# Two gathered columns per chunk taken by ScalarE instead of one, with the addresses computed in a block, and VectorE taking one of them in every third chunk of layer 2

## The chip, the cores and the metric

The kernel runs on one core of one Trainium2 chip. The metric is the device time of one execution in microseconds. The median of three timed runs of the kernel before is 7896.71 us (7891.11 to 7897.71).

## The reference, cut to what matters

A graph network with N = 12500 nodes of 96 features, E = 400000 edges and 32 features per edge. First h = relu(layernorm(x)). Then two layers of the same kind, the second on the output of the first:

```
msg = h[src] @ W_msg + edge_attr @ W_edge          # one row of 96 per edge
agg = segment_max(msg, dst)                        # 0 where a node has no edge
h   = leaky_relu(agg + h @ W_root + b)
```

and the result is x plus the output of the second layer. The edges come sorted by dst; src is random, so h[src] (or h @ W_msg, gathered by src) is a gather of 400000 rows of 384 bytes per layer.

## The kernel before, in words

Every phase is written by hand for each engine, with semaphores; there is no planner, and each engine runs its instructions in the order of the code.

**Phases.** norm_pass makes h, its transposed copy `feat_t` (96 partitions x 12500 nodes, float32, in SBUF, 4 bytes per node and partition) and the table h @ W_msg in DRAM (`msg_table[0]`). Then come the edges of layer 1, the node pass `mid` (which makes `feat_t` and `msg_table[1]` of layer 2), the edges of layer 2, and the node pass `fin`.

**Edges.** Partition p owns 3125 consecutive edges. They are taken in 125 chunks (CHUNKS) of T = 25 columns; a column is 128 edges, one per partition. Buffers form a ring of three slots (RING); chunk k uses slot c = k % 3. The main loop over i handles three chunks per turn.

**One chunk, by engine, before the change.**
- SyncE (`ids_loads`, `attr_loads`, `edge_store`) loads the 25 x 128 src numbers (`ids`), once more the src numbers of the last column on one partition (`picks`), and the edge features, and stores the chunk three back.
- GpSimd (`gather_edges`, L386) issues one indirect DMA per column for the first TG = 24 columns: 128 rows of `msg_table` into `rows`.
- ScalarE (`edge_pass`, `pick`) makes the 25th column without a DMA. `act.load` (L702) brings 32 node numbers (BATCH) from `picks` into registers. Then, per node number, the address in `feat_t` is computed from the register (L704) and one column of `feat_t`, 96 partitions x 1 element, is copied into `pick_t` (L705). A column of 128 edges takes 4 batches. Two of them stand ahead of, and two behind, the copies that bring the turned edge features from PSUM to SBUF (L724, L726, L727) and the copy of the segment penalties (L721).
- TensorE transposes the edge features (L520), in layer 1 counts dst with a histogram of 25 matmuls (L507), waits for all gathers of the chunk (L530), and then makes the messages in 7 groups of up to 4 columns (QUADS), in 4 PSUM banks: edge features times W_edge (L540), plus the gathered rows by an identity matmul (L543), and in the last group, which is the 25th column alone, plus `pick_t` times W_msg (L548), for which it waits on `picked` (L547).
- VectorE takes a running maximum along the columns (L958), 25 instructions per chunk, each freeing a part of a bank; in layer 1 it also makes the one-hot rows for the histogram (L935, L938).

What orders the engines: `picked` (TensorE waits for ScalarE), `copied` and `turned` (transposes and their copies), `msg_ready` (7 per chunk: frees the slots of `rows`, `pick_t` and `attr_t` three chunks later), `columns` (VectorE frees banks and the slots of `run` and `pen`), `gathered`, `picks_loaded`, `ids_loaded`, `attr_loaded`, `stored` (DMAs).

The two lines around which the change turns, of `pick`:

```
node = act.snap(ids_of[n], min_val=0, max_val=N - 1)
ins = act.copy(pick_t[:, c, at + n:at + n + 1], feat_t[0:D, bass.ds(node, 1)])
```

Of the kernel before, what the change touches and what calls it, by code (L numbers as in the profile page):

```python
# [20 lines left out]

# [8 lines left out]
I32 = mybir.dt.int32  # L30
# [3 lines left out]
P = 128  # L34
N, D = 12500, 96
E, DE = 400000, 32
# [25 lines left out]
LAST = LEFT - 1  # L62
PICKED = 1
TG = T - PICKED
BATCH = 32
# [30 lines left out]
def build(nc, x, src, dst, edge_attr, w_msg, w_edge, w_root, bias, out):  # L96
    with ExitStack() as ctx:  # L97
# [54 lines left out]
        feat_by_tile = feat_t[:, :].rearrange("d (p n) -> d n p", n=NODES)  # L152
        picks = sb("picks", [1, RING, PICKED * P], I32)
        pick_t = sb("pick_t", [D, RING, PICKED * P])
        end_ids = sb("end_ids", [P, NR, GT], I32)
# [60 lines left out]
        class EdgePhase:  # L216

            def __init__(s, name):
                s.attr_loaded, s.ids_loaded = sems(name + "_attr_loaded", RING), sems(name + "_ids_loaded", RING)
                s.picks_loaded, s.picked = sems(name + "_picks_loaded", RING), sem(name + "_picked")  # L220
# [31 lines left out]
        fin = NodePhase("fin", gathers=True, tables=False)  # L252
        edges = [EdgePhase("edge0"), EdgePhase("edge1")]

# [4 lines left out]
        def _(sp):  # L259
# [16 lines left out]
            def ids_loads(ph, i, c):  # L276

                k = RING * i + c
                wait_slot(sp, ph.gathered[c], 16 * TG * i)
                sp.dma_start(ids[:, c, :], src_chunks[:, k, :]).then_inc(ph.ids_loaded[c], 16)  # L280

                wait_slot(sp, ph.picked, k - RING + 1)
                with nc.allow_non_contiguous_dma(reason="one column of src on one partition"):
                    sp.dma_start(picks[:, c, :].rearrange("o (a p) -> o a p", p=P),
                                 src_columns[bass.ds(k, 1), TG:T, :]).then_inc(ph.picks_loaded[c], 16)

# [58 lines left out]
        def _(pool):  # L345
# [28 lines left out]
            def gather_edges(ph, table, tables_stored):  # L374
# [4 lines left out]
                def step(i, slots=RING, last=False):  # L379
                    for c in range(slots):  # L380
# [55 lines left out]
        def _(pe):  # L436
# [73 lines left out]

            def edge_pass(ph, layer):
                def step(i, slots=RING, last=False):
                    for c in range(slots):
                        k = RING * i + c

                        pe.wait_ge(ph.attr_loaded[c], 16 * (i + 1))
                        wait_slot(pe, ph.copied, 3 * k)
                        for g, (t, n) in enumerate(QUADS):
                            into = turn_a if g < 4 else turn_b
                            tr = pe.transpose(into[0:n * DE, (g % 4) * P:(g % 4 + 1) * P],  # L520
                                              attr[:, c, t * DE:(t + n) * DE], ident[:, :])
                            if g in (3, NQ - 1):
                                tr.then_inc(ph.turned, 1)
# [4 lines left out]
                        one_by_one = last and c == LAST  # L528
                        if not one_by_one:
                            pe.wait_ge(ph.gathered[c], 16 * TG * (i + 1))  # L530
                        for g, (t, n) in enumerate(QUADS):
                            if one_by_one and layer == 0 and g == HISTOGRAM_LAST:
                                histogram(k)
                            rest = max(0, min(n, TG - t))
                            if one_by_one and rest:
# [6 lines left out]
                            if rest:  # L542
                                mm = pe.matmul(to[:, 0:rest * D], ident[:, :], rows[:, c, t * D:(t + rest) * D],  # L543
                                               start=False, stop=True)
                            for u in range(max(t, TG), t + n):
                                if u == TG:
                                    pe.wait_ge(ph.picked, k + 1)  # L547
                                mm = pe.matmul(to[:, (u - t) * D:(u - t + 1) * D],  # L548
                                               pick_t[:, c, (u - TG) * P:(u - TG + 1) * P], w_msgs[layer][:, :],
                                               start=False, stop=True)  # L550
                            mm.then_inc(ph.msg_ready, 1)

                step(0)
                with pe.Fori(1, FULL) as i:
# [40 lines left out]
        def _(act):  # L595
# [100 lines left out]

            ids_of = [act.alloc_register(f"pick{n}") for n in range(BATCH)]

            def pick(ph, c, first, last):

                for at in range(first, last, BATCH):
                    act.load(ids_of, picks[0:1, c, at:at + BATCH])  # L702
                    for n in range(BATCH):
                        node = act.snap(ids_of[n], min_val=0, max_val=N - 1)  # L704
                        ins = act.copy(pick_t[:, c, at + n:at + n + 1], feat_t[0:D, bass.ds(node, 1)])  # L705
                return ins

            def edge_pass(ph, turned, setup=None):
                def step(i, slots=RING):
                    for c in range(slots):  # L710
                        k = RING * i + c

                        wait_slot(act, ph.msg_ready, NQ * (k - RING + 1))
                        act.wait_ge(ph.picks_loaded[c], 16 * (i + 1))
                        apart(act)
                        pick(ph, c, 0, PICKED * P // 2)
                        if setup is not None and isinstance(k, int) and k == 0:
                            setup()
# [4 lines left out]
                        act.wait_ge(ph.turned, 2 * k + 1)  # L723
                        act.copy(attr_t[:, c, 0:4 * P], turn_a[:, 0:4 * P]).then_inc(ph.copied, 1)  # L724
                        act.wait_ge(ph.turned, 2 * k + 2)
                        act.copy(attr_t[:, c, 4 * P:(NQ - 1) * P], turn_b[:, 0:(NQ - 5) * P]).then_inc(ph.copied, 1)  # L726
                        act.copy(attr_t[0:DE, c, (NQ - 1) * P:NQ * P], turn_b[0:DE, (NQ - 5) * P:(NQ - 4) * P]  # L727
                                 ).then_inc(ph.copied, 1)
# [6 lines left out]
                step(FULL, LEFT)  # L735

# [12 lines left out]
        def _(dve):  # L749
# [174 lines left out]
            def edge_pass(ph, layer):  # L924
# [7 lines left out]
                def one_hots(k):  # L932
# [8 lines left out]
                    ).then_inc(hot_made, 1)  # L941

                def step(i, slots=RING, last=False):
                    for c in range(slots):
# [17 lines left out]
                        if layer == 0:  # L962
                            dve.wait_ge(hist_done, k + 1)
                            dve.tensor_tensor(hist[:, :], hist[:, :], spare_bank[0:NP, 0:NODES], ALU.add
                                              ).then_inc(hist_added, 1)

                step(0)
                if layer == 0:
# [14 lines left out]
            def count_ends():  # L983
# [10 lines left out]
                own(dve.tensor_tensor(ends[:, :], ends[:, :], some[:, :], ALU.mult))  # L994

            norm_pass()
            prepare_edges()
# [33 lines left out]
```

## Time and profile before

| | |
|---|---|
| median of the timed runs | 7896.71 us |
| the profiled execution's own time | 7905.36 us |
| its span, first to last instruction | 7903.6 us |
| busy: TensorE, VectorE, ScalarE, GpSimd | 3542.4, 2892.3, 3685.2, 5913.8 us |
| mean granted TensorE clock | 0.67 |

Busy time is the time in which an engine had an instruction in execution, overlaps counted once. Instructions that only the engine's sequencer handles (register arithmetic, loads into registers, waits, the issue of a DMA) are not busy time; the idle time that they leave is put down as "issue". In the profile the engines are called PE (TensorE), DVE (VectorE), ACT (ScalarE), POOL (GpSimd) and SP (SyncE); a q behind the name (ACTq) means an instruction of the sequencer. L and a number is a line of the kernel before.

### The profile page before, as it was taken

What the parts mean: (1) busy time and instruction counts of PE and PEld (TensorE: products, weight loads), DVE (VectorE), ACT (ScalarE), POOL (GpSimd) and SP (SyncE); (2) the same over time, 40 slices, a digit from 0 to 9 for tenths busy, and PEclk for the clock granted to TensorE, in tenths of its full rate; (3) what the DMA queues carried; (4) which work ended last, traced back from release to release, by engine and by line L of the source; (5) the groups of instructions that cost most, each with busy time, mean ns of one, the idle gap of its engine ahead of it and who ended that gap; (6) DMA issues with size and microseconds to landing.
All of it is one profiled execution on the core that took longest, in us unless ns stands there. A gap on an engine that the chain in (4) does not pass through costs nothing. (4 is left out here: it accounts for less than half of the span.)

```text
span 7903.6 us, 123956 instructions
## 1 busy us (share of the span) xinstructions
PE 3542.4 (45%) x12882; PEld 2268.6 (29%) x12882; DVE 2892.3 (37%) x7095; ACT 3685.2 (47%) x33142; POOL 5913.8 (75%) x6254
## 2 busy tenths in 40 slices
PE   5454444544445444444644344343433434343343
PEld 4333333333333333333532222222222222222223
DVE  5544444444444444444322222222222222222222
ACT  4444444444444444444344444444444444444441
POOL 6777777777777777777777777777777777777776
PEclk9666666666666666666666666666666666666665
DMA  3333333333333333333323333333333333333333
GB/s 106 96 99 92 97 93 97 96 94 98 93 97 92 97 99 93 97 92 97 85 81 97 92 98 92 96 92 97 99 92 96 92 97 96 93 98 92 96 90 103
DMA packets 359316, 750.36 MB, mean 95 GB/s; under 512 B 182440, under 2 KB 195196, under 8 KB 326716
## 3 DMA queue, kind: packets, MB, share of 16 engines
q0 software_dynamic: 198528, 305.34, 17.6%
q1 hardware_dynamic: 150448, 422.60, 15.3%
q10 hardware_dynamic: 9612, 16.35, 0.7%
q14 instruction: 714, 5.85, 0.2%
q8 instruction: 14, 0.23, 0.0%
HBM read 422.02 MB, written 321.80 MB: 94 GB/s over the span
## 5 line engine op out<-in xcount | busy, mean ns | idle before, releaser
L386 POOL DMA_INDIRECT rows<-msg_table,ids x6000 | 5686.0, 948 | 1855.4 <-issue 1842.0
L705 ACT COPY pick_t<-feat_t 96x1 f32 x32000 | 3310.9, 191 | 2171.5 <-issue 2171.5
L958 DVE SCALAR_TENSOR_TENSOR run<-run,pen,bank 128x96 f32<-128x96 f32 x6250 | 1968.2, 315 | 4737.7 <-PE bank L543 4383.5
L540 PE MATMUL bank<-w_blocks,attr_t 128*128 128x384 f32 (+1 forms) x3500 | 1691.8, 571 | 3305.0 <-DMA rows<-msg_table,ids 3223.3
L540 PEld LDWEIGHTS bank<-w_blocks,attr_t 128*128 128x128 f32 (+1 forms) x3500 | 768.9, 234 | 3950.3 <-issue 3522.6
L543 PE MATMUL bank<-rows,ident 128*128 128x384 f32 x3000 | 1457.9, 573 | 0.0
L724 ACT COPY attr_t<-turn_a 128x512 f32<-128x512 f32 x250 | 146.5, 586 | 1724.6 <-PE turn_a L520 1724.6
L543 PEld LDWEIGHTS bank<-rows,ident 128*128 128x128 f32 x3000 | 695.7, 232 | 556.6 <-issue 286.2
L507 PE MATMUL spare_bank<-hot 128*125 128x100 bf16 x3125 | 362.8, 308 | 885.2 <-DVE hot L938 885.2
L507 PEld LDWEIGHTS spare_bank<-hot 128*125 128x125 bf16 x3125 | 342.6, 228 | 921.1 <-DVE hot L938 920.7
L935 DVE TENSOR_TENSOR hot<-iota_bank,node_p 128x3125 bf16<-128x3125 f32 x125 | 426.6, 3413 | 10.4 <-issue 10.3
L938 DVE TENSOR_TENSOR hot<-iota_bank,node_j 128x2500 bf16<-128x2500 f32 x125 | 344.0, 2752 | 0.0
L418 POOL DMA_INDIRECT node_in<-run_rows,end_ids x200 | 193.5, 968 | 65.9 <-issue 54.3
L520 PE MATMUL turn_a<-ident,attr 128*128 128x128 f32 x1000 | 151.6, 273 | 1.1 <-ACT msg_out L648 0.7
L473 PE MATMUL bank<-w_root,feat_t 97*125 97x96 f32 x400 | 100.3, 436 | 78.4 <-DVE node_in L837 78.4
L520 PE MATMUL turn_b<-ident,attr 128*128 128x128 f32 x750 | 123.4, 274 | 0.0
L520 PEld LDWEIGHTS turn_a<-ident,attr 128*128 128x128 f32 x1000 | 118.8, 148 | 1.6 <-ACT msg_out L648 0.9
L473 PEld LDWEIGHTS bank<-w_root,feat_t 97*125 97x125 f32 x400 | 95.2, 325 | 82.8 <-DVE node_in L837 82.7
L548 PE MATMUL bank<-w_msg,pick_t 96*128 96x96 f32 x500 | 115.4, 312 | 0.0
L462 PE MATMUL bank<-w_msg,feat_t 96*125 96x96 f32 x400 | 98.8, 433 | 1.4 <-ACT feat_t L638 1.4
L837 DVE TENSOR_TENSOR node_in<-node_in,bank 125x480 f32<-125x480 f32 x40 | 26.2, 654 | 199.1 <-DMA node_in<-run_rows,end_ids 199.1
L462 PEld LDWEIGHTS bank<-w_msg,feat_t 96*125 96x125 f32 x400 | 95.6, 326 | 2.6 <-issue 2.1
(96 smaller groups left out, 751.2 us busy)
## 6 DMA issues: line engine op xcount, KB each, us to landing
run_rows<-run SPq DMA_DIRECT2D x248, 1200.0 KB, 4.5
attr<-in_edge_attr SPq DMA_DIRECT2D x250, 400.0 KB, 3.3
rows<-msg_table,ids POOLq DMA_INDIRECT x6000, 2.5
msg_table<-msg_out ACTq DMA_DIRECT2D x40, 234.4 KB
out<-msg_out ACTq DMA_DIRECT2D x20, 234.4 KB
rows<-in_x SPq DMA_DIRECT2D x20, 210.0 KB
msg_out<-in_x SPq DMA_DIRECT2D x20, 210.0 KB
ids<-in_src SPq DMA_DIRECT2D x250, 12.5 KB, 1.7
```

The costliest lines, as they stand in the source:

```text
L386: pool.indirect_dma_start(out=rows[:, c, t * D:(t + 1) * D], out_offset=None, in_=table, in_offset=bass.IndirectOffsetOnAxis(ap=ids[:, c, ...
L418: pool.indirect_dma_start(out=node_in[:, b, j * D:(j + 1) * D], out_offset=None, in_=run_rows, in_offset=bass.IndirectOffsetOnAxis(ap=end_ ...
L462: mm = pe.matmul(bank[b % 2][0:NP, j * D:(j + 1) * D], feat_by_tile[0:D, GT * q + j, :], w_msgs[layer][:, :], start=True, stop=True)
L473: mm = pe.matmul(to[0:NP, j * D:(j + 1) * D], feat_by_tile[:, GT * q + j, :], w_roots[layer][:, :], start=True, stop=True)
L507: mm = pe.matmul(spare_bank[0:NP, 0:NODES], hot_p[:, t, :], hot_j[:, t, :], start=(t == 0), stop=(t == T - 1))
L520: tr = pe.transpose(into[0:n * DE, (g % 4) * P:(g % 4 + 1) * P], attr[:, c, t * DE:(t + n) * DE], ident[:, :])
L540: pe.matmul(to, attr_t[0:n * DE, c, g * P:(g + 1) * P], w_blocks[layer][0:n * DE, 0:n * D], start=True, stop=False)
L543: mm = pe.matmul(to[:, 0:rest * D], ident[:, :], rows[:, c, t * D:(t + rest) * D], start=False, stop=True)
L705: ins = act.copy(pick_t[:, c, at + n:at + n + 1], feat_t[0:D, bass.ds(node, 1)])
L935: dve.tensor_tensor(hot_p, iota_bank[:, 0:NP].unsqueeze(1).to_broadcast([P, T, NP]), node_p[:, bass.ds(T * k, T)].unsqueeze(2).to_broadcas ...
L938: dve.tensor_tensor(hot_j, iota_bank[:, 0:NODES].unsqueeze(1).to_broadcast([P, T, NODES]), node_j[:, bass.ds(T * k, T)].unsqueeze(2).to_br ...
L958: dve.scalar_tensor_tensor(out=run[:, c, t * D:(t + 1) * D], in0=was, scalar=pen[:, c, t:t + 1], in1=bank[BANK_OF[g]][:, s * D:(s + 1) * D ...
```

## The change

ScalarE takes two columns of every chunk (BY_ACT), and GpSimd gathers 23. In layer 2, in the chunks of slot 1, ScalarE takes one column and VectorE the other (BY_DVE). The column's node numbers are still loaded in batches of 32; all 32 addresses of a batch are now lowered ahead of its 32 copies, into registers of the batch's own, and `donate` lets the loaded register stand for the number without a move into another. TensorE transposes the edge features of chunk k + 1 before the matmuls of chunk k, and ScalarE copies them out (`attr_out`) behind the picks of chunk k. The wait `setup` (for the constants) goes ahead of the first chunk. The semaphore `picked` becomes two, and `turns` counts how many chunks up to (i, c) raise each.

```diff
-PICKED = 1
-TG = T - PICKED
+BY_ACT = [[2, 2, 2], [2, 1, 2]]
+BY_DVE = [[0, 0, 0], [0, 1, 0]]
...
+def turns(columns, i, c):
+    each = [int(n > 0) for n in columns]
+    return sum(each) * i + sum(each[:c + 1])
...
+                s.tg = [T - a - d for a, d in zip(s.by_act, s.by_dve)]
...
             def ids_loads(ph, i, c):
-                wait_slot(sp, ph.gathered[c], 16 * TG * i)
+                wait_slot(sp, ph.gathered[c], 16 * ph.tg[c] * i)
...
-                wait_slot(sp, ph.picked, k - RING + 1)
...
+                if ph.by_act[c]:
+                    wait_slot(sp, ph.picked_by_act, turns(ph.by_act, i - 1, c))
+                if ph.by_dve[c]:
+                    wait_slot(sp, ph.picked_by_dve, turns(ph.by_dve, i - 1, c))
...
-                        for t in range(TG):
+                        for t in range(ph.tg[c]):
                             pool.indirect_dma_start(
...
                         k = RING * i + c
+                        if not (last and c == LAST):
+                            turn_attr(*((i, c + 1) if c + 1 < RING else (i + 1, 0)))
                         if layer == 0 and not (last and c == LAST):
                             histogram(k)
...
+                            for u in range(max(t, tg), t + n):
+                                if u == tg and ph.by_act[c]:
+                                    pe.wait_ge(ph.picked_by_act, turns(ph.by_act, i, c))
+                                if u == tg + ph.by_act[c]:
+                                    pe.wait_ge(ph.picked_by_dve, turns(ph.by_dve, i, c))
...
-            def pick(ph, c, first, last):
+            def pick(c, first, last):
                 for at in range(first, last, BATCH):
+                    batch = next(batches)
+                    ids_of = [act.alloc_register(f"pick{batch}_{n}") for n in range(BATCH)]
                     act.load(ids_of, picks[0:1, c, at:at + BATCH])
-                    for n in range(BATCH):
-                        node = act.snap(ids_of[n], min_val=0, max_val=N - 1)
-                        ins = act.copy(pick_t[:, c, at + n:at + n + 1], feat_t[0:D, bass.ds(node, 1)])
+                    nodes = [act.snap(r, donate=True, min_val=0, max_val=N - 1) for r in ids_of]
+                    picked = [feat_t[0:D, bass.ds(node, 1)] for node in nodes]
+                    for column in picked:
+                        act.lower_ap(column)
+                    for n, column in enumerate(picked):
+                        ins = act.copy(pick_t[:, c, at + n:at + n + 1], column)
                 return ins
...
+                def attr_out(k, c):
+                    wait_slot(act, ph.msg_ready, NQ * (k - RING + 1))
+                    act.wait_ge(ph.turned, 2 * k + 1)
+                    act.copy(attr_t[:, c, 0:4 * P], turn_a[:, 0:4 * P]).then_inc(ph.copied, 1)
...
-                        pick(ph, c, 0, PICKED * P // 2)
...
+                        if ph.by_act[c]:
+                            wait_slot(act, ph.msg_ready, NQ * (k - RING + 1))
+                            act.wait_ge(ph.picks_loaded[c], 16 * (i + 1))
+                            apart(act)
+                            pick(c, 0, ph.by_act[c] * P).then_inc(ph.picked_by_act, 1)
+                        if not (last and c == LAST):
+                            attr_out(k + 1, (c + 1) % RING)
...
-                        pick(ph, c, PICKED * P // 2, PICKED * P).then_inc(ph.picked, 1)
...
                 act.wait_ge(turned, NT * NG)
+                if setup is not None:
+                    setup()
+                attr_out(0, 0)
...
# VectorE, edge_pass: pick as ScalarE's, with dve.tensor_copy; in step, ahead of the first column:
+                            if t == 0 and ph.by_dve[c]:
+                                dve.wait_ge(ph.picks_loaded[c], 16 * (i + 1))
+                                apart(dve)
+                                pick(c, ph.by_act[c] * P, (T - ph.tg[c]) * P).then_inc(ph.picked_by_dve, 1)
```

## Rows read from the trace of the kernel before

**Rows 1.** The page: header, busy time by engine, chain that ended last.
```profile
span 7903.6 us, 123956 instructions
...
PE 3542.4 (45%) x12882; PEld 2268.6 (29%) x12882; DVE 2892.3 (37%) x7095; ACT 3685.2 (47%) x33142; POOL 5913.8 (75%) x6254
...
DMA 1%; POOL 1%; issue 0%; DVE 0%; POOLq 0%; DVEq 0%
```

**Rows 2.** Busy time in 3000 us of each layer's edges.
```profile
core 0: us, PE busy (x) PEld busy (x) DVE busy (x) ACT busy (x) POOL busy (x), PEclk, DMA share, GB/s
500.00:3500.00 3000.00, 1464.85 (x6000) 954.05 (x6000) 1404.35 (x2800) 1441.60 (x13181) 2268.52 (x2400) 0.67 0.34 95
4500.00:7500.00 3000.00, 1177.61 (x3500) 681.49 (x3500) 787.34 (x2500) 1442.37 (x13190) 2268.57 (x2400) 0.67 0.34 95
```

**Rows 3.** Waits of GpSimd, 500 to 3500 us: waiter, waited for, us, times, longest.
```profile
POOL rows L386 <- issue: 731.8, 2400, 0.3
```

**Rows 4.** GpSimd's timeline: start, us, engine, line, operation, idle before.
```profile
2001.21 0.94 POOL L386 DMA_INDIRECT rows<-msg_table,ids  x1 [0.31 <-issue]
2002.46 0.95 POOL L386 DMA_INDIRECT rows<-msg_table,ids  x1 [0.30 <-issue]
```

**Rows 5.** ScalarE by line, 500 to 3500 us: count, busy, mean ns, idle before.
```profile
L705 ACT COPY pick_t<-feat_t 96x1 f32 x12781 | 1322.5, 191 | 868.1 <-issue 868.1
L724 ACT COPY attr_t<-turn_a 128x512 f32<-128x512 f32 x100 | 58.6, 586 | 689.0 <-PE turn_a L520 689.0
L721 ACT COPY pen<-penalty 128x25 f32 x100 | 21.3, 213 | 0.5
```

**Rows 6.** ScalarE's timeline over about one chunk of layer 1.
```profile
2004.86 3.27 ACT L705 COPY pick_t<-feat_t 96x1 f32 x32 [1.90 <-issue]
2010.21 0.39 ACT L705 COPY pick_t<-feat_t 96x1 f32 x3 [2.09 <-issue]
2010.79 2.96 ACT L705 COPY pick_t<-feat_t 96x1 f32 x29 [0.19 <-issue]
2015.64 3.27 ACT L705 COPY pick_t<-feat_t 96x1 f32 x32 [1.89 <-issue]
2018.92 0.21 ACT L721 COPY pen<-penalty 128x25 f32 x1
2027.09 0.59 ACT L724 COPY attr_t<-turn_a 128x512 f32<-128x512 f32 x1 [7.96 <-PE turn_a L520]
2027.57 0.38 ACT L726 COPY attr_t<-turn_b 128x256 f32<-128x256 f32 x1
2027.84 0.25 ACT L727 COPY attr_t<-turn_b 32x128 f32<-32x128 f32 x1
```

**Rows 7.** The picks' lines: count, ns min/median/max, first and last start (ACTq: sequencer).
```profile
L702 ACTq TENSOR_LOAD <-picks x1000: 1938/1961/3443, 93.6 to 7740.6; - x167
...
L704 ACTq FUSED_REGOPS  x32000: 44/44/56, 95.8 to 7745.6; - x199
...
L705 ACT COPY pick_t<-feat_t x32000: 187/191/194, 95.9 to 7745.7; 96x1 f32 x199
```

**Rows 8.** VectorE's timeline: small instructions without a wait between them.
```profile
21.58 0.43 DVE L782 BATCH_NORM_AGGREGATE moments<-stats 125x2 f32<-125x6 f32 x5
```

**Rows 9.** Waits of VectorE, 4500 to 7500 us.
```profile
DVE run L958 <- PE bank L543: 2007.6, 195, 21.4
DVE run L958 <- ACT pen L721: 126.6, 6, 21.2
```

**Rows 10.** VectorE's only long write to SBUF beside the gathers, and GpSimd's timeline there.
```profile
L969 DVE MEMSET feat_t<- x1: 10475/10475/10475, 199.3 to 199.3; 1x12500 f32 x1
...
205.29 0.95 POOL L386 DMA_INDIRECT rows<-msg_table,ids  x1 [0.30 <-issue]
206.55 0.95 POOL L386 DMA_INDIRECT rows<-msg_table,ids  x1 [0.30 <-issue]
```

**Rows 11.** The page: matmuls on the picked column.
```profile
L548 PE MATMUL bank<-w_msg,pick_t 96*128 96x96 f32 x500 | 115.4, 312 | 0.0
```

**Rows 12.** Waits of SyncE, 500 to 3500 us.
```profile
SPq L280 <- DMA rows<-msg_table,ids: 1671.4, 100, 18.3
```

More of the change, by code:

```diff
@@ L20 @@
 from contextlib import ExitStack
+import itertools
 import numpy as np
@@ L62 @@
 LAST = LEFT - 1
-PICKED = 1
-TG = T - PICKED
+BY_ACT = [[2, 2, 2], [2, 1, 2]]
+BY_DVE = [[0, 0, 0], [0, 1, 0]]
+MOST = max(a + d for l in range(2) for a, d in zip(BY_ACT[l], BY_DVE[l]))
 BATCH = 32
@@ L152, in build @@
         feat_by_tile = feat_t[:, :].rearrange("d (p n) -> d n p", n=NODES)
-        picks = sb("picks", [1, RING, PICKED * P], I32)
-        pick_t = sb("pick_t", [D, RING, PICKED * P])
+        picks = sb("picks", [1, RING, MOST * P], I32)
+        pick_t = sb("pick_t", [D, RING, MOST * P])
         end_ids = sb("end_ids", [P, NR, GT], I32)
@@ L511, in edge_pass, with turn_attr @@
             def edge_pass(ph, layer):
+                def turn_attr(i, c):
+                    k = RING * i + c
+                    pe.wait_ge(ph.attr_loaded[c], 16 * (i + 1))
+                    wait_slot(pe, ph.copied, 3 * k)
+                    for g, (t, n) in enumerate(QUADS):
+                        into = turn_a if g < 4 else turn_b
+                        tr = pe.transpose(into[0:n * DE, (g % 4) * P:(g % 4 + 1) * P],
+                                          attr[:, c, t * DE:(t + n) * DE], ident[:, :])
+                        if g in (3, NQ - 1):
+                            tr.then_inc(ph.turned, 1)
                 def step(i, slots=RING, last=False):
@@ L533, in step @@
                                 histogram(k)
-                            rest = max(0, min(n, TG - t))
+                            rest = max(0, min(n, tg - t))
                             if one_by_one and rest:
@@ L543, in step @@
                                 mm = pe.matmul(to[:, 0:rest * D], ident[:, :], rows[:, c, t * D:(t + rest) * D],
[L544 to L547, printed above, removed]
+                                               start=False, stop=(t + n <= tg))
+                            for u in range(max(t, tg), t + n):
[3 more added lines that the diff above has]
+                                    pe.wait_ge(ph.picked_by_dve, turns(ph.by_dve, i, c))
                                 mm = pe.matmul(to[:, (u - t) * D:(u - t + 1) * D],
-                                               pick_t[:, c, (u - TG) * P:(u - TG + 1) * P], w_msgs[layer][:, :],
-                                               start=False, stop=True)
+                                               pick_t[:, c, (u - tg) * P:(u - tg + 1) * P], w_msgs[layer][:, :],
+                                               start=False, stop=(u == t + n - 1))
                             mm.then_inc(ph.msg_ready, 1)
+                turn_attr(0, 0)
                 step(0)
@@ L706, in pick @@
                 return ins
             def edge_pass(ph, turned, setup=None):
-                def step(i, slots=RING):
+                def attr_out(k, c):
+                    wait_slot(act, ph.msg_ready, NQ * (k - RING + 1))
+                    act.wait_ge(ph.turned, 2 * k + 1)
+                    act.copy(attr_t[:, c, 0:4 * P], turn_a[:, 0:4 * P]).then_inc(ph.copied, 1)
+                    act.wait_ge(ph.turned, 2 * k + 2)
+                    act.copy(attr_t[:, c, 4 * P:(NQ - 1) * P], turn_b[:, 0:(NQ - 5) * P]).then_inc(ph.copied, 1)
+                    act.copy(attr_t[0:DE, c, (NQ - 1) * P:NQ * P], turn_b[0:DE, (NQ - 5) * P:(NQ - 4) * P]
+                             ).then_inc(ph.copied, 1)
@@ L710, in step @@
+                def step(i, slots=RING, last=False):
                     for c in range(slots):
                         k = RING * i + c
-                        wait_slot(act, ph.msg_ready, NQ * (k - RING + 1))
-                        act.wait_ge(ph.picks_loaded[c], 16 * (i + 1))
-                        apart(act)
-                        pick(ph, c, 0, PICKED * P // 2)
-                        if setup is not None and isinstance(k, int) and k == 0:
-                            setup()
                         wait_slot(act, ph.columns, T * (k - RING + 1))
@@ L721, in step @@
                         act.copy(pen[:, c, :], penalty[:, bass.ds(T * k, T)]).then_inc(ph.pen_ready, 1)
[L723 to L728, printed above, removed]
@@ L941, in one_hots, with pick @@
                     ).then_inc(hot_made, 1)
+                def pick(c, first, last):
+                    for at in range(first, last, BATCH):
+                        batch = next(batches)
+                        ids_of = [dve.alloc_register(f"dve_pick{batch}_{n}") for n in range(BATCH)]
+                        dve.load(ids_of, picks[0:1, c, at:at + BATCH])
+                        nodes = [dve.snap(r, donate=True, min_val=0, max_val=N - 1) for r in ids_of]
+                        picked = [feat_t[0:D, bass.ds(node, 1)] for node in nodes]
+                        for column in picked:
+                            dve.lower_ap(column)
+                        for n, column in enumerate(picked):
+                            ins = dve.tensor_copy(pick_t[:, c, at + n:at + n + 1], column)
+                    return ins
                 def step(i, slots=RING, last=False):
@@ L965, in step @@
                                               ).then_inc(hist_added, 1)
+                dve.wait_ge((norm if layer == 0 else mid).copied, NT * NG)
                 step(0)
@@ L994, in count_ends @@
                 own(dve.tensor_tensor(ends[:, :], ends[:, :], some[:, :], ALU.mult))
+            batches = itertools.count()
             norm_pass()
```

29 lines of the change are left out of this document (12 added, 17 removed).

## The prediction

> **What bounds the kernel now.** I began at the page, and its chain of waits is no help: the shares it lists add up to a few per cent, so it lost its thread [rows 1]. The busy shares name GpSimd first, at 75%, but 75% over stages says little. So I took stretches of 3000 us in each layer's edge pass [rows 2]: both hold 2400 gathers, 24 per chunk, so 100 chunks, 30.0 us each, the same with and without the histogram. There GpSimd waits for nothing but itself: 2400 gaps of 0.3 us, all "issue" [rows 3], and a gather starts every 1.25 us [rows 4]. 24 x 1.25 = 30.0: the number of gathers sets the chunk, and a chunk with 23 would take 28.75 us.
>
> ScalarE is next. Per chunk it waits 6.9 us for the turned edge features (689.0 us in 100 chunks [rows 5]), so its own work is 23.1 us. Of that, picks: busy 1322.5 + issue 868.1 us for 12781 copies, which is 399.4 batches of 32, so 5.48 us per batch and 21.9 us per column. The rest, 1.2 us, is the penalty copy (0.21) and the three copies from PSUM (27.09 to 28.09) [rows 6]. So ScalarE has 6.9 us to spare, and a second column at today's price wants 21.9.
>
> **The change part by part.**
>
> *GpSimd, one gather fewer.* 250 gathers of 1.25 us go: 313 us, if GpSimd stays the bound.
>
> *ScalarE, a second column.* All turns on the price of a batch. Today's, in parts: a load of 32 registers, 1.96 us [rows 7], nothing of it under copies: a run of 32 takes 3.27 us and the gap behind it is 1.9 [rows 6]. Copies start 0.099 us apart ((3.27 - 0.19)/31), though one lasts 0.191: they overlap. In those 0.099 us the sequencer spends 0.044 on the address [rows 7], which leaves 0.055 for the copy. So 1.96 + 32 x 0.099 = 5.13, and 0.35 of stalls (a run broken by 0.19 us [rows 6], and dispatch) makes 5.48.
>
> After the change the same work stands in another order: load, 32 addresses, 32 copies.
> - Load: 1.96, the same 32 numbers.
> - Addresses: the sequencer still has to do them, now where no copy runs beside. Between 0 (if several pack into one instruction) and 32 x 0.044 = 1.41. Of three register operations each (move, times 4, plus base) `donate` drops the move: I take two thirds, 0.94.
> - Copies: between 0.055 (only the sequencer's rest) and 0.099 apart. The nearest row of small instructions with nothing between them is VectorE's, 5 in 0.43 us, 0.086 each at most [rows 8]. I take the middle, 0.077: 2.46 us.
> - What the new order hides: without an address between them, copies can pile up ahead of the engine, and the next load start while they run. The trace shows none of this; it is worth between nothing and the whole load. I take the 0.35 of stalls and 0.5 of the load.
>
> Sum: 1.96 + 0.94 + 2.46 + 0.35 - 0.85 = 4.86 us. Eight batches and 1.2 make 40.1 us per chunk of layer 1, against 28.75 for GpSimd: ScalarE becomes the bound, by far.
>
> The Trainium skill, "Advanced Engine Details and Errata", Engine Queue Depths, gives ScalarE a queue of 8 on trn2; no row here shows its depth. By it eight copies, 0.62 us, would be hidden instead of 0.85; a batch 5.09 us and the time about 10,020.
>
> *VectorE takes one in layer 2.* In 42 of 125 chunks ScalarE has 4 batches instead of 8, on average 6.66: 6.66 x 4.86 + 1.2 = 33.6 us per chunk, still above 28.75. VectorE's own batches, bounded by ScalarE's load and rows 8: 1.96 + 0.94 to 1.41 + 32 x 0.086 = 5.7 to 6.1 us, some 24 us in one chunk of three. It idles 2134 of 3000 us there [rows 9], 64 us in three chunks of 30. Behind the picks on VectorE stand the chunk's 25 running maxima, so TensorE waits for banks and finishes that chunk some us later. `rows`, `pick_t` and `attr_t` have three slots, so GpSimd and ScalarE do not notice: 0, and if that cover failed, at most the 24 us in 42 chunks, 1.0 ms.
>
> *What else moves.* TensorE transposes a chunk earlier and gets one more small product per chunk, 115.4/250 = 0.46 us [rows 11]; it is busy under half of the time [rows 2]: 0. Copying features out a chunk early removes ScalarE's 6.9 us wait: it then works without a pause, which the 40.1 assumes. SyncE's new waits concern picks of three chunks back, and stand behind its wait for that chunk's gathers, 16.7 us a chunk [rows 12]; the attribute load and the store behind them start as before: 0. The first picks, which began at 93.6 us [rows 7], wait for the constants now: once, under one chunk, left out.
>
> *Sum.* Edges: 125 x (40.1 + 33.6) = 9,213 us. The rest of the span: 7903.6 - 250 x 30.0 = 403.6. Together 9,617. The profiled execution's own time is 1.8 us above its span and 8.7 above the median of the runs: 9,610.
>
> **The rivals.** Each is the same sum with another price.
>
> *A, faster: the load vanishes under the copies.* If the copies pile up deep enough for load and addresses to run beneath them, a batch costs what the engine's run costs, 3.27, a chunk 27.4, and GpSimd bounds again: 250 x 28.75 + 403.6 - 6.9 = 7,584. The point from which it decides: faster below 3.76 us per batch (layer 1 at 31.25, layer 2 at 28.75, together 2 x 30.0), the full gain below 3.44. For it: copies overlap already, and 0.055 is left of their pitch; 1.96 + 32 x 0.055 = 3.72, addresses free, gives 7,861. Against it: today no part of a load lies under a copy.
>
> *B, slower still: a batch keeps its price.* Reordering takes no work away, and what it hides is only assumed: 5.48 us gives 125 x (45.0 + 37.7) + 397 = 10,740. For it: the copies' pitch may be the engine's own, and then the addresses only move into the gap.
>
> *C, VectorE's copies hold up GpSimd.* If a copy in SBUF locks GpSimd out of making descriptors for its 0.15 us, 42 x 128 copies cost 806 us, and where A holds the time is 8,390; where ScalarE bounds, it hides. Against it: a long write of VectorE to SBUF left the 1.25 us alone [rows 10], though that was a memset. This is the "DVE blocks DMA" trap of the Trainium skill ("SBUF — State Buffer", SBUF: two separate sides); by its "VectorE: DVE Perf Modes", What auto-detection actually checks, the mode behind it asks for a dimension to split, and one element per partition has none.
>
> *D, the change does not do what it says:* the addresses are computed ahead and again at each copy. 1.96 + 1.41 + 3.17 + 0.35 = 6.89, time 13,300.
>
> **How the numbers follow.** Forecast (4.1 to 5.2 us per batch: 8,250 to 10,230) 0.45; B 0.27; A 0.19; C 0.03; D 0.03; a batch at 3.76, so no change, 0.03. Within 0.2% is what a measurement of this kernel can tell from no change. Faster 0.19, same 0.03, slower 0.78. The range takes in B and reaches into A's nearer half: 7,800 to 10,950; outside lie the deep end of A and D. Forecast's own range beside it: 8,250 to 10,230.
>
> **What would show it.** Right: gathers no longer 1.25 us apart throughout, GpSimd waiting for `msg_ready` at each chunk's start; ScalarE without its wait for the transposes; TensorE waiting for `pick_t`; 58,624 picked copies on ScalarE, 5,376 on VectorE, 5,750 gathers; chunks of some 40 us in layer 1 and 34 in layer 2. The price of a batch is read from its run and gap: copies closer than 0.099 us, and a gap longer than 1.9 by the addresses. Wrong: runs and gaps adding to under 3.76 us, or loads that start while copies still run for a microsecond and more. C would show as gathers longer than 0.95 us in the slot-1 chunks of layer 2.

## The result, and the profile after

The changed kernel takes 10,436 us (median of 4 runs) against 7,896 (median of 4): 1.322 times as long, 95% interval 1.320 to 1.324. The forecast was 9,610 with a range of 7,800 to 10,950: the side and the new bound were right, the size was 826 us short, and the result lies above the forecast's own narrower range (8,250 to 10,230) and nearer to rival B's 10,740.

The page of the kernel after: header, busy time by engine, shares of the chain of waits by engine and by line, then four groups (busy time and mean of one | idle time before them and its releaser).

```profile
span 10435.4 us, 147836 instructions
...
PE 3680.5 (35%) x13382; PEld 2502.2 (24%) x13382; DVE 3228.3 (31%) x12471; ACT 5949.3 (57%) x59766; POOL 5667.2 (54%) x6004
...
ACT 54%; issue 25%; ACTq 17%; POOL 1%; PE 1%; DVE 1%; DMA 0%; DVEq 0%; POOLq 0%; SPq 0%
...
L735 ACT COPY pick_t<-feat_t 96x1 f32 x58624 | 5611.2, 187 | 4053.8 <-issue 4032.6
L402 POOL DMA_INDIRECT rows<-msg_table,ids x5750 | 5436.7, 946 | 4462.8 <-PE bank L572 2701.7
...
L572 PE MATMUL bank<-w_msg,pick_t 96*128 96x96 f32 x1000 | 346.1, 447 | 5185.5 <-ACT pick_t L735 5185.5
...
L991 DVE COPY pick_t<-feat_t 96x1 f32 x5376 | 340.3, 140 | 566.6 <-issue 566.6
```

Unlike before [rows 1], the chain can be followed: it is ScalarE's (ACT), its sequencer's (ACTq: loads and addresses) and the "issue" between its copies (idle time with nothing that the profile shows to wait for), 96% together. GpSimd fell from 75% busy to 54%: its gathers still last 946 ns, but they now wait for the product on the picked columns, and that product for ScalarE. The same in waits (waiter, waited for, us, times, longest). GpSimd's from 500 to 3500 us, where all 2400 gaps of before were its own [rows 3]:

```profile
POOL rows L402 <- PE bank L572: 1048.5, 69, 16.6
POOL rows L402 <- issue: 462.0, 1516, 0.3
```
TensorE's in the same stretch, once in each of 69 chunks:
```profile
PE bank L572 <- ACT pick_t L735: 1580.8, 69, 24.9
```
SyncE's waits were for the gathers before [rows 12]; SyncE now follows ScalarE too:
```profile
SPq L300 <- ACT pick_t L735: 2736.6, 69, 40.8
```

ScalarE by line in the same 3000 us (beside [rows 5]):

```profile
L735 ACT COPY pick_t<-feat_t 96x1 f32 x17608 | 1685.4, 187 | 1217.2 <-issue 1217.2
L743 ACT COPY attr_t<-turn_a 128x512 f32<-128x512 f32 x69 | 39.6, 574 | 0.0
```
Its timeline around the start of a chunk (beside [rows 6]; idle time before in brackets):
```profile
2024.00 3.06 ACT L735 COPY pick_t<-feat_t 96x1 f32 x32 [2.29 <-issue]
2029.09 3.06 ACT L735 COPY pick_t<-feat_t 96x1 f32 x32 [2.02 <-issue]
2032.06 0.57 ACT L743 COPY attr_t<-turn_a 128x512 f32<-128x512 f32 x1
...
2032.96 0.21 ACT L754 COPY pen<-penalty 128x25 f32 x1
2034.70 3.06 ACT L735 COPY pick_t<-feat_t 96x1 f32 x32 [1.54 <-issue]
2041.65 3.06 ACT L735 COPY pick_t<-feat_t 96x1 f32 x32 [3.88 <-issue]
```

17608 copies are 550.25 batches, so 2902.6 us of copies and gaps (1685.4 + 1217.2) are 5.28 us per batch, against 5.48 before, 4.86 forecast and the 3.76 below which the change would have been faster. The regular batch is shorter: runs start 5.09 us apart (2024.00, 2029.09), a run of 3.06 and a gap of 2.02. The wait for the turned features is gone, as forecast. Chunks last 43.6 us in layer 1 (from one penalty copy to the next, mean) and 42.9, 22.7 and 44.1 by slot in layer 2, mean 36.5; forecast 40.1 and 33.6.

ScalarE's sequencer, its loads (count, ns min/median/max, first and last start; compare [rows 7]):

```profile
L729 ACTq TENSOR_LOAD <-picks x1832: 1951/1967/4333, 115.6 to 10266.6; - x184
```
And its address instructions:
```profile
L733 ACTq FUSED_REGOPS  x20152: 61/74/88, 117.8 to 10269.6; - x200
```

Instruction by instruction, one regular batch reads: a load begins 0.90 us before the last copy of the batch ahead starts, with ten copies still to start, and takes 1.97. Eleven register instructions follow 0.101 apart, three addresses in each. The first copy starts 1.14 us after the load's end, and 31 more follow 0.0926 us apart, 2.87 us in all. 1.97 + 1.14 + 2.87 - 0.90 = 5.08.

### The profile page after: what moved, and what is told of

It is laid out like the page before. It is cut to its first block, busy times and chain, and to the rows that moved or that the text cites. A ratio compares the mean times of both kernels' runs of the same rounds, so it can differ in the third digit from the quotient of the medians.

```text
span 10435.4 us, 147836 instructions
## 1 busy us (share of the span) xinstructions
PE 3680.5 (35%) x13382; PEld 2502.2 (24%) x13382; DVE 3228.3 (31%) x12471; ACT 5949.3 (57%) x59766; POOL 5667.2 (54%) x6004
## 4 chain that ended last, share of the span: by engine, by line
ACT 54%; issue 25%; ACTq 17%; POOL 1%; PE 1%; DVE 1%; DMA 0%; DVEq 0%; POOLq 0%; SPq 0%
ACT pick_t L735 52%; ACTq L733 14%; ACTq L729 3%; POOL node_in L434 1%; ACT attr_t L743 1%; ACT attr_t L745 1%; PE bank L478 0%; ACT attr_t L746 0%; DMA node_in<-run_rows,end_ids 0%; ACT pen L754 0%; PE bank L572 0%; DVE run L1014 0%; PE bank L562 0%; PE turn_a L464 0%; DVE pick_t L991 0%
## 5 line engine op out<-in xcount | busy, mean ns | idle before, releaser
L735 ACT COPY pick_t<-feat_t 96x1 f32 x58624 | 5611.2, 187 | 4053.8 <-issue 4032.6
L402 POOL DMA_INDIRECT rows<-msg_table,ids x5750 | 5436.7, 946 | 4462.8 <-PE bank L572 2701.7
L572 PE MATMUL bank<-w_msg,pick_t 96*128 96x96 f32 x1000 | 346.1, 447 | 5185.5 <-ACT pick_t L735 5185.5
L572 PEld LDWEIGHTS bank<-w_msg,pick_t 96*128 96x128 f32 x1000 | 242.3, 296 | 5327.7 <-ACT pick_t L735 5279.7
L565 PE MATMUL bank<-rows,ident 128*128 128x384 f32 (+1 forms) x3000 | 1302.8, 519 | 0.0
L991 DVE COPY pick_t<-feat_t 96x1 f32 x5376 | 340.3, 140 | 566.6 <-issue 566.6
L535 PE MATMUL turn_a<-ident,attr 128*128 128x128 f32 x1000 | 246.1, 396 | 2.5 <-ACT attr_t L746 1.4
L535 PEld LDWEIGHTS turn_a<-ident,attr 128*128 128x128 f32 x1000 | 200.2, 227 | 3.9 <-issue 2.3
L535 PE MATMUL turn_b<-ident,attr 128*128 128x128 f32 x750 | 196.9, 396 | 0.0
L535 PEld LDWEIGHTS turn_b<-ident,attr 128*128 128x128 f32 x750 | 133.2, 190 | 0.0
```

The source lines that it names most:

```text
L402: pool.indirect_dma_start(out=rows[:, c, t * D:(t + 1) * D], out_offset=None, in_=table, in_offset=bass.IndirectOffsetOnAxis(ap=ids[:, c, ...
L572: mm = pe.matmul(to[:, (u - t) * D:(u - t + 1) * D], pick_t[:, c, (u - tg) * P:(u - tg + 1) * P], w_msgs[layer][:, :], start=False, stop=( ...
L735: ins = act.copy(pick_t[:, c, at + n:at + n + 1], column)
L991: ins = dve.tensor_copy(pick_t[:, c, at + n:at + n + 1], column)
```

## The experiments

**Theory.** ScalarE bounds each chunk. A batch is load, addresses and copies in series, less what runs ahead. **Rivals:** another move of the change costs, VectorE's part or the earlier transposes; the addresses' place matters; a load has a fixed price. Two figures in the texts on record are one gather off: one picked column leaves 24 gathers (30.0 us), two leave 23 (28.75), not 23 and 22.

**1. One column on ScalarE.**
```
BY_ACT = [[1, 1, 1], [1, 1, 1]]
BY_DVE = [[0, 0, 0], [0, 0, 0]]
```


> The changed kernel, but ScalarE takes 1 column in every chunk and VectorE none, as many columns as before; addresses ahead, edge features turned a chunk ahead and the other moves stay. Theory (ScalarE's batch of 32 is 5.08 us and a little for long loads, and nothing else of the change counts): ScalarE needs 4 x 5.3 + 1.3 = 22.5 us a chunk, GpSimd with its 23 gathers 28.75, so GpSimd bounds it again and the time is that of before, 7,870 to 7,920 us. Rival (the moves themselves, turning ahead or VectorE's late start, cost): 7,950 us or more.

7,904 us beside 7,905 for the kernel before on that chip, one run each; chunks of 29.9 and 30.0 us. GpSimd's waits from 500 to 3500 us are its own again:
```profile
POOL rows L402 <- issue: 731.6, 2400, 0.3
```
The moves of the change that remain in it cost nothing where GpSimd bounds the chunk. The loss comes with the second column.

**2. ScalarE alone, VectorE's part undone.**
```
BY_ACT = [[2, 2, 2], [2, 2, 2]]
BY_DVE = [[0, 0, 0], [0, 0, 0]]
```


> The changed kernel without VectorE's part: ScalarE takes 2 columns in all chunks of both layers. Theory (ScalarE's own sequence bounds each chunk): the slot that lasted 22.7 us in layer 2 becomes one of 43 us, 42 times: 10,436 + 42 x 20.5 = 11,300 us, and the other slots keep 43 to 44 us. Rival (VectorE's plain copies slow ScalarE's or GpSimd's work beside them): the other slots get shorter as VectorE leaves, and the time ends below 11,200 us.

11,308 us: the slot that VectorE had relieved went from 22.7 to 43.6, the others stayed (43.0, 44.1). VectorE's column saves the 871 us of ScalarE's batches that it replaces and delays no other chunk. Nor does it hold up GpSimd: gathers that ran beside those copies in the changed kernel took 944 ns, 946 is the mean of all, and they started 1.25 us apart.

**3 and 4. Fewer registers per load.**
```
BATCH = 16        # and BATCH = 8 in the next run
```


> The changed kernel with 16 registers loaded at a time instead of 32, on both engines. Theory (the register load costs by the register, about 0.06 us each, and about 0.93 us of each gap lies under the copies still queued): per 32 copies 2.96 + 2 x (0.98 + 0.56 - 0.93) = 4.2 us instead of 5.08, a layer 1 chunk of 35 us, layer 2 about 29.5, 8,450 us; the load shows about 1.0 us. Rival 1 (a load costs about 2 us whatever its count): 2.96 + 2 x (1.97 + 0.56 - 0.93) = 6.2 us, a layer 1 chunk of 51 us, about 12,100 us; the load shows 1.9 us or more. Rival 2 (the gap is the load's latency only, with addresses already beside it): between 9,500 and 10,400 us.

> The changed kernel with 8 registers loaded at a time. Theory (cost by the register; a gap of 0.49 + 0.28 = 0.77 us is below the 0.93 us of queued copies): the gaps vanish, ScalarE copies at its own 0.093 us, 8 x 3.0 + 1.3 = 25.3 us a chunk, below the 27.5 us of 22 gathers: GpSimd bounds it and the time falls below before, to 7,580 to 7,700 us. Rival 1 (a load costs about 2 us whatever its count): 2.96 + 4 x (1.97 + 0.28 - 0.74) = 9.0 us a batch of 32, about 17,000 us. In between: a fixed part and a part by the register, read from the loads' durations in this run and the one with 16.

9,221 and 9,189 us, against 8,450 and 7,580 to 7,700 expected. The sequencer's loads with 16 registers:
```profile
L729 ACTq TENSOR_LOAD <-picks x3664: 1004/1019/3363, 116.0 to 9052.5; - x193
```
And with 8:
```profile
L729 ACTq TENSOR_LOAD <-picks x7328: 534/544/2187, 115.1 to 9020.9; - x199
```
544, 1019 and 1967 ns for 8, 16 and 32: 59 ns a register and 70 fixed, so the load's price by the register is shown. The rest of the theory missed: with 8 the gaps should have vanished and did not. ScalarE's timeline with 8:
```profile
2003.18 0.84 ACT L735 COPY pick_t<-feat_t 96x1 f32 x8 [0.21 <-issue]
2004.24 0.84 ACT L735 COPY pick_t<-feat_t 96x1 f32 x8 [0.21 <-issue]
2005.29 0.84 ACT L735 COPY pick_t<-feat_t 96x1 f32 x8 [0.21 <-issue]
```
Eight copies every 1.055 us, 4.22 per 32, and with 16 it is 4.27. The next load now begins while most of the last copies still wait, so the sequencer never pauses, and its own work is the floor: load 0.54, three address instructions and the step behind them 0.31, which leaves 0.20 for issuing eight copies, 0.025 each. Shorter batches hide the copies under the sequencer; nothing hides the sequencer. With 32, a batch costs 0.86 us more: the sequencer issues copies faster than the engine starts them, one each 0.0926 us, and so waits.

The regular price is not the whole chunk. With 8, a chunk of layer 1 lasts 37.9 us, of which 37.6 are found: 33.8 of regular batches, 1.4 of other work, about 1.6 of loads that took longer than their median (412 us in 250 chunks, see experiment 8), and 0.8 in which ScalarE waits for VectorE, from 500 to 3500 us in 79 chunks:
```profile
ACT pen L754 <- DVE run L1014: 65.7, 26, 2.7
```

**5. The address again just ahead of each copy.**
```
-                    picked = [feat_t[0:D, bass.ds(node, 1)] for node in nodes]
-                    for column in picked:
-                        act.lower_ap(column)
-                    for n, column in enumerate(picked):
-                        ins = act.copy(pick_t[:, c, at + n:at + n + 1], column)
+                    for n, node in enumerate(nodes):
+                        ins = act.copy(pick_t[:, c, at + n:at + n + 1], feat_t[0:D, bass.ds(node, 1)])
```


> The changed kernel, but each of ScalarE's copies has its address worked out just ahead of it, as before the change; 2 columns and all else stay. Theory (ScalarE's own sequence bounds the chunk, and the addresses ahead save a little of it): the batch is the 5.48 us of before instead of 5.08, a layer 1 chunk 45 us and a layer 2 chunk about 37.7, 125 x (45.1 + 37.7) + 404 = 10,750 us, 10,650 to 10,850. Rival (addresses ahead lengthened the load's gap by as much as they saved between the copies): 10,300 to 10,500 us.

10,461 us, 25 more than the changed kernel and hardly clear of what runs of one kernel differ by: the rival's figure. The sequencer's addresses in this run:
```profile
L732 ACTq FUSED_REGOPS  x58624: 37/37/43, 118.2 to 10295.5; - x200
```
ScalarE's timeline:
```profile
2000.95 3.07 ACT L732 COPY pick_t<-feat_t 96x1 f32 x32 [1.89 <-issue]
2005.88 2.14 ACT L732 COPY pick_t<-feat_t 96x1 f32 x22 [1.86 <-issue]
2008.19 1.02 ACT L732 COPY pick_t<-feat_t 96x1 f32 x10 [0.17 <-issue]
```
The pitch is 0.092 us, not the 0.099 of before, since an address takes 37 ns instead of 44 [rows 7]: the donated register saves the move, wherever the address stands. The load now begins as the last copy starts, so nothing of it is hidden. Addresses ahead hide 0.90 us and cost a block of 1.11 that stands beside nothing, but end the short stalls: even. By line from 500 to 3500 us:
```profile
L732 ACT COPY pick_t<-feat_t 96x1 f32 x17590 | 1708.7, 187 | 1170.2 <-issue 1165.1
```
That is 5.24 us per batch, no more than the 5.28 with the addresses ahead. So the fall from 5.48 came without the new order, which by itself gave nothing; the dropped move alone is worth 32 x 0.007 = 0.22.

**6. No loads, no addresses.** ScalarE's registers are loaded and its addresses worked out once; every batch copies the first batch's nodes.
```
+            kept = []
...
-                    ids_of = [act.alloc_register(f"pick{batch}_{n}") for n in range(BATCH)]
-                    act.load(ids_of, picks[0:1, c, at:at + BATCH])
-                    nodes = [act.snap(r, donate=True, min_val=0, max_val=N - 1) for r in ids_of]
+                    if not kept:
+                        ids_of = [act.alloc_register(f"pick{batch}_{n}") for n in range(BATCH)]
+                        act.load(ids_of, picks[0:1, c, at:at + BATCH])
+                        kept.extend(act.snap(r, donate=True, min_val=0, max_val=N - 1) for r in ids_of)
+                    nodes = kept
```


> The changed kernel, with ScalarE's registers and addresses loaded once and kept: all its batches copy the nodes of the first one. Left out: the register load and the address block of all batches but the first, so the output is not the reference's. Theory (load and addresses in ScalarE's instruction stream are the whole of what was lost): copies at 0.093 us, 8 x 2.96 + 1.3 = 25.0 us a chunk, below GpSimd's 23 gathers of 1.25 = 28.75; GpSimd bounds every chunk, 250 x 28.75 + 404 = 7,590 us, 7,550 to 7,650. Rival (another wait of the change, on PE, on VectorE's picks or on the loads by SP, bounds it too): above 7,750 us.

7,596 us. ScalarE's timeline, a whole chunk in one row:
```profile
2005.23 23.80 ACT L738 COPY pick_t<-feat_t 96x1 f32 x256
```
GpSimd's waits from 500 to 3500 us:
```profile
POOL rows L402 <- issue: 732.7, 2404, 0.3
```
256 copies in 23.80 us, 0.093 apart: the engine's own pitch (the time from one start to the next). GpSimd waits only for itself again. Everything lost was the sequencer's loads and addresses; without them the kernel takes 300 us less than before.

**7. Loads kept, one address of 32.** All copies of a batch read the first register's column.
```
-                    picked = [feat_t[0:D, bass.ds(node, 1)] for node in nodes]
-                    for column in picked:
+                    picked = [feat_t[0:D, bass.ds(nodes[0], 1)]] * BATCH
+                    for column in picked[:1]:
                         act.lower_ap(column)
```


> The changed kernel with its register loads as they are, but all 32 copies of one of ScalarE's batches read the column of the first register: one address is worked out instead of 32, so the output is not the reference's. Theory (load and addresses are paid one after the other, copies are in part under both): the gap between batches falls from 2.2 to about 1.2 us, the batch to 4.05, a layer 1 chunk to about 35 and layer 2 to the 28.75 us of GpSimd or a little over: 8,350 to 8,550 us. Rival 1 (the addresses lie under the copies already): 10,200 to 10,440 us. Rival 2 (the load alone costs nothing once the addresses are out, it would run under the copies): 7,590 us.

8,667 us. ScalarE's timeline:
```profile
2000.28 3.08 ACT L735 COPY pick_t<-feat_t 96x1 f32 x32 [0.98 <-issue]
2004.34 3.23 ACT L735 COPY pick_t<-feat_t 96x1 f32 x32 [0.97 <-issue]
...
2013.15 3.08 ACT L735 COPY pick_t<-feat_t 96x1 f32 x32 [0.51 <-issue]
2019.43 3.08 ACT L735 COPY pick_t<-feat_t 96x1 f32 x32 [3.20 <-issue]
```
The batch is 4.06 us, as expected: 31 addresses cost 1.02, undiminished, and the load 0.97 after what hides. The time is over the expectation by gaps like the 3.20: loads over their median add 402 us in this run.

**8. When a load is long.** In the changed kernel two of three chunks have one long gap, the 3.88 us above. There the load took 3.83 us, and SyncE had issued the 1200 KB write of `run` 1.73 us before it began. Of all ScalarE's loads, the 138 that began within 3 us after that write's issue took 3.7 us on average, those from 3 to 12 us after it 1.97. Of the 36 others over 2.3 us, 35 were under way when such a write was issued, so "all others 1.97" in the text on record is not exact. The write's issue in the changed kernel:
```profile
2034.95 0.36 SPq L310 DMA_DIRECT2D run_rows<-run  x1
```
```
-            def edge_store(ph, i, c, first=0, last=T):
-                sp.wait_ge(ph.columns, T * (RING * i + c) + last)
+            def edge_store(ph, i, c, first=0, last=T, later=0):
+                sp.wait_ge(ph.columns, T * (RING * i + c) + last + later)
...
-                        edge_store(ph, i - 1, c)
+                        edge_store(ph, i - 1, c, later=4)
```


> The changed kernel, but SP writes the 1200 KB of run of one chunk to HBM 4 columns into the next chunk's reductions, about 13 us later; the reference's output stays. In the changed kernel the register loads that start within 3 us of that write's issue took 3.7 us, all others 1.97. Theory (the write makes the load long): the second loads of a chunk are 1.97 us again, loads are long only where one starts within 3 us of the write at its new place; most fall clear of it in layer 1, whose chunk goes from 43.6 to 42.0 us: about 10,240 us, 10,100 to 10,400. Rival (the place in ScalarE's code makes it long, by the fetch of its instructions): the second loads stay at 3.7 us and the time at 10,436.

10,363 us. SyncE's issue of the write:
```profile
2068.36 0.36 SPq L310 DMA_DIRECT2D run_rows<-run  x1
```
ScalarE around it:
```profile
2062.56 3.06 ACT L735 COPY pick_t<-feat_t 96x1 f32 x32 [2.02 <-issue]
2067.64 3.06 ACT L735 COPY pick_t<-feat_t 96x1 f32 x32 [2.02 <-issue]
2074.59 3.06 ACT L735 COPY pick_t<-feat_t 96x1 f32 x32 [3.88 <-issue]
```
The long gap went with the write: in layer 1 it is now the load before a chunk's fourth batch in slot 0 (3.71 us on average), shorter in slot 1 (2.66), gone in slot 2, whose chunk fell from 44.2 to 42.4 us. The second loads of a chunk are back at 1.96 to 1.97 there (medians by slot). In layer 2 the second load of slot 2, regular before, is the one that the write now meets, and 41 of 41 are long. VectorE's loads behave alike: in the third run of experiments 9 to 11, with 8 registers a load, 125 of them began 1 to 2 us after a write's issue and took 1.86 us on average, against a median of 0.60. So the write makes the load long, not the place in the code; how is open. The gain was less than expected because two of three slots still met the write.

**9 to 11. Divisions meant to beat both kernels.** The sequencer's price leaves room for about 1.6 columns a chunk on ScalarE ((28.75 - 1.4) / (4 x 4.22)), less what long loads and the waits for VectorE take. Three divisions of the columns, with 8 registers a load; the semaphores count slots without a pick to match.
```
BATCH = 8
BY_ACT = [[2, 1, 1], [2, 1, 1]]   # all three runs
BY_DVE = [[0, 1, 1], [0, 1, 1]]   # first run
BY_DVE = [[0, 1, 0], [0, 1, 1]]   # second run
BY_DVE = [[0, 1, 0], [1, 1, 1]]   # third run
```


> A division meant to beat both: two columns less for GpSimd in every chunk as in the change, but ScalarE takes 2, 1, 1 columns over the three slots and VectorE 0, 1, 1, in both layers, with 8 registers a load. Theory: ScalarE 5.33 batches of 32 at 4.22 + 1.3 = 23.8 us a chunk on average; VectorE 16 x 1.235 = 19.8 us a column, so 27.3 us a chunk on average in layer 1 (14.1 of its own) and 21.1 in layer 2; GpSimd's 28.75 bounds both, 7,590 us, up to 7,700 with waits between slots. Rival (three slots in the ring are too few to level a chunk of 34 us with one of 14 on VectorE): layer 1 at about 32.2 us a chunk, 8,020 us.

> The division of the run before it, with VectorE's column in one of three chunks of layer 1 instead of two; layer 2 as it was. That run took 30.22 us a chunk in layer 1, with PE waiting 11 us at a time for VectorE's one-hots and reductions, and 28.72 in layer 2, GpSimd's. Theory (VectorE bounded layer 1): GpSimd bounds layer 1 again, at a mean of 23.33 gathers, 29.2 us; 7,818 - 125 x 1.0 = 7,690 us, 7,670 to 7,720. Rival (ScalarE's slot of 2 columns, 38.9 us long, is what the others can't level out): no gain, 7,800 us or more.

> The same, and in layer 2 VectorE takes a column in all three chunks: 3, 2, 2 columns taken from GpSimd. Theory: VectorE has 7.9 + 19.8 = 27.7 us a chunk, just below GpSimd's 22.67 x 1.25 = 28.3, so layer 2 falls from 28.72 to 28.4 us: 40 us less than with two, about 7,650 us. Rival (VectorE, or the wait for its column at the end of each chunk's products, bounds it): 7,690 to 7,800 us.

- First: 7,818 us, 0.990 of before (0.989 to 0.992), between the theory's figure and the rival's. Layer 2 at 28.72 us a chunk is GpSimd's; layer 1, at 30.22, is not.
- Second: **7,681 us, 0.972 of before (0.970 to 0.973)**, chunks of 29.02 and 28.78.
- Third: 8,063 us, 1.020 of before (1.018 to 1.022); layer 2 at 31.95. Both figures on record were far too low.

TensorE's waits in the first, 1000 to 3500 us, layer 1:
```profile
PE spare_bank L528 <- DVE hot L980: 687.1, 83, 11.2
PE bank L567 <- DVE run L1019: 566.8, 56, 10.7
```
In the third, 4500 to 7500 us, layer 2:
```profile
PE bank L567 <- DVE run L1019: 1913.1, 94, 23.7
```
GpSimd's in the second, 4500 to 7000 us, where its own pitch is all but alone:
```profile
POOL rows L407 <- issue: 606.4, 1989, 0.3
```
VectorE's column in too many chunks makes TensorE wait for one-hots and running maxima. In the third run, layer 2, VectorE is itself the bound; its work by line, 4500 to 7500 us:
```profile
L996 DVE COPY pick_t<-feat_t 96x1 f32 x12019 | 873.4, 141 | 1315.3 <-issue 1300.8 <-ACT pen L759 11.0
L1019 DVE SCALAR_TENSOR_TENSOR run<-run,pen,bank 128x96 f32<-128x96 f32 x2350 | 738.7, 314 | 80.7 <-PE bank L577 1.1
```
By the profile it waits for other engines for 12.1 of 3000 us. 12019 copies are 93.9 columns, 23.3 us each with their loads, and the maxima of 94 chunks take 8.7 us each: 32.0 us, the chunk. The theory had 19.8 and 7.9, without long loads and other pauses, and the maxima at their busy time alone. In layer 1 of the first run VectorE waits for TensorE too (143.9 us from 1000 to 3500); that three slots can't level a long chunk unless a short one follows is a likely reason there, not tried by itself. Layer 1's gain in the second run came as the theory said, and against its rival.

## Why the prediction was right, and 826 us short

- **The bound before, one gather fewer.** Right: with loads and addresses out, the kernel took 7,596 us against the 7,584 of rival A's bound.
- **ScalarE becomes the bound.** Right, by the chain, TensorE's wait and experiment 6. That the stated range held is owed to rival B, whose price it took in; the forecast's own range did not hold.
- **Load, 1.96 us.** Right for the regular load. Not foreseen: the write of `run` makes some long. All 1832 loads of the changed kernel average 2.126 us, 0.16 over their median: 290 us in all. Before, no load began within 4 us after that write.
- **Addresses, 0.94.** Mis-sized: 1.11. They do pack three to an instruction, but each of these takes 0.101, not 0.044.
- **Copies, 0.077 apart, 2.46.** The term that failed most: 0.0926, 2.96 us. The 0.055 that the sequencer leaves was taken as a price that the engine could follow; 256 copies in a row show that it cannot.
- **Hidden, 0.85 (0.5 of the load, 0.35 of stalls).** Too little: a load begins 0.90 us before the last copy starts, so 0.99 before that copy's pitch of 0.0926 is over, and the short stalls are mostly gone. From a load's start to the end of the last copy it is 1.09 us, which the prediction had named as a sign of being wrong; the batch did not get cheaper by it than forecast, since copies and addresses cost more. What is over the regular 5.08 is 0.20, chiefly the long loads. The Trainium skill ("Advanced Engine Details and Errata", Engine Queue Depths) gives ScalarE a queue of 8; here ten copies were still to start when a load began, and the sums go by the ten. The prediction's 5.09 us per batch by that depth hits the regular 5.08 by luck: its errors in the other terms cancelled.
- **Sum.** +0.20 from the load's end to the first copy (1.14), +0.50 for the copies, -0.29 for what hides and what stalls (-0.99 + 0.20 instead of -0.85 + 0.35): 5.28 instead of 4.86. 0.42 x (8 + 6.66) x 125 = 770 of the 826 us. The rest is ScalarE's other work, 1.4 us a chunk instead of 1.2.
- **VectorE, 24 us a column and nothing on the path.** Right: 21.5 us (8061.12 to 8082.58 in one chunk of after), and no other slot moved in experiment 2.
- **Other moves at 0.** Right where GpSimd bounds the chunk, by experiment 1: 7,904 against 7,905. Wrong for the store of `run`, which was to start as before: in layer 1 its issue now follows ScalarE's last copy of a chunk by 2.64 to 2.81 us, and in slots 1 and 2 it made the second load long in all 83 chunks. Such loads, in both layers, are most of the 290 us above.
- **A, the load vanishes.** Its point of decision, 3.76 us, was not reached at 32, 16 or 8 registers a load: with 8 the sequencer's own work is 4.22 per 32. With one load of 32 it would be 1.97 + 1.14 + 32 x 0.025 = 3.9 if it never waited for the engine, an estimate from the rows above.
- **B, the price stays.** Its reason was right, and the forecast's gain from the new order was not there: the copies' pitch is the engine's, so the addresses only move into the gap (experiment 5: 5.24 us per batch in the old order, 5.28 in the new). Its price of 5.48 was not: without the move that `donate` drops, the old order takes 10,461 us, not 10,740.
- **C, a lock on GpSimd.** Not seen: gathers of 944 ns, 1.25 us apart, beside the copies, and layer 2 at 28.72 us with two in three chunks on VectorE.
- **D, addresses twice.** Not so: 20152 address instructions, eleven to a batch.

## What to carry to other kernels

Many small instructions with addresses from registers can be priced by the engine's sequencer, as here: add up what it does for each (load the register, work out the address, issue), and the engine's own pitch separately; the larger sum is the floor, and reordering moves a kernel at best towards it. Before work goes to an idle engine, compare that floor with the slack in microseconds, not the busy share. Here 1.33 columns fitted where 2 did not. A helper engine needs the same sum: VectorE's column and maxima, 32.0 us, did not fit into GpSimd's 28.3. And a kernel with a new bound has its transfers at new times: look at what they now meet.

## What the runs showed of the hardware that was not expected

- A register load from SBUF on ScalarE takes 70 ns and 59 per register (544, 1019, 1967 ns for 8, 16, 32), and 1.7 us more with 32 where a 1200 KB write from SBUF had been issued 1 to 2 us before.
- Three addresses share a sequencer instruction of 74 ns (these start 0.101 us apart) when they are worked out together, 0.034 us each; one by itself takes 37 ns.
- Ten copies had been issued and not started when the sequencer went on to the next load; issuing one took about 0.025 us, by difference, where the sequencer did not wait, and the engine starts one each 0.0926.
